# GNN stack on eight cores: layer 2 divides its softmax on VectorE behind the product with the values, GpSimd no longer takes 1 off x, and the job lists are written anew

## The chip, the cores and the metric

One Trainium2 chip, 8 cores. Each core works alone on 8 units of two graphs (128 graphs in all), with the same program. The metric is the device time of the slowest core in microseconds (us). TensorE multiplies matrices into PSUM banks, ScalarE (ACT) evaluates functions and copies, VectorE (DVE) does elementwise work and reductions, GpSimd (POOL) does elementwise work too, and the sync engine's queue (SP) issues the transfers.

## The reference

Four layers, each on `h = relu(layernorm(x))` and each added to `x`. The second layer is the one that is changed:

```
# x is 128 graphs x 128 nodes x 256 features; layernorm has no weights
x = x + L0(relu(layernorm(x)))      # two MLPs, two graph attentions
x = x + L1(relu(layernorm(x)))      # 4-head graph attention, below
x = x + L2(relu(layernorm(x)))      # 4-head dot-product attention, output has a bias bo
x = x + L3(relu(layernorm(x)))      # bilinear attention

def L1(x, adj, W, a):               # H = 4 heads of 64 features
    Wh = einsum("bnf,hfd->bhnd", x, W)
    e = leaky_relu(ei[:, :, :, None] + ej[:, :, None, :])   # ei, ej = Wh . a
    e = where(adj > 0, e, MASK)
    att = softmax(e, axis=-1)
    h = einsum("bhij,bhjd->bhid", att, Wh)
    return elu(h)                   # max(h, 0) + min(exp(h), 1) - 1
```

## The kernel before

A unit is two graphs; `x[u]` stays in SBUF as 128 nodes by 512 numbers from the load to the store. Each engine has a hand-written list of jobs in fixed order, such as `bp(3, 1, 0)`: job, unit, layer, graph. Semaphores link the lists: a job waits for what it reads, and the engine stands still until that is there, whatever comes behind it in its list. Two tables say where things lie: `BANK_JOBS` gives the 8 PSUM banks their jobs in order, and `PAGE_TILES` gives 53 SBUF pages of 128x512 their tenants in order; `room` makes a writer wait until the tenant before has been read for the last time. So all four layers of eight units are interleaved, and only these lists and tables set the order.

The names used below, with their lines in the kernel before. Layer 0: `dots` (L1065) multiplies the values with the attention vectors, `diag` (L1072) puts the sums on a diagonal, `s1`/`s2` (L504, L545) spread them over the bank; `elu_u` (L1087, L1089) and `elu_f` (L1099) are its elu; `m2_lo` (L1110) ends the split of an input, `h2` is the product that needs it. Every layer has `stats` (L1015 to L1019) on VectorE, `rstd` (L1291, L1293) on GpSimd and `normalise` (L1024) on VectorE, and then transposes (L418) on TensorE; layer 1 (the second) calls them `b_stats(u, 1)` and so on, the third `b_stats(u, 2)`, the fourth `c_...`. The second layer's chain is: `rows_3` (L1148), `s_l1` (L584, L585) the scores, `b_lrelu`, `b_less_max` (L1152), `b_exp` (L839, with the sums of the rows), `b_inverse` (L1161), `b_norm` (L1316, GpSimd: a 128x512 tile times the inverses, one for each graph), `bp` (L418, transposes), `b_pt` (L847), `v_l1` (L599, the product with the values), `b_e` (L852, the exponential of the bank), `elu` (L1172, L1175). `x1_less_1` (L1321) is a pass of GpSimd over `x` that takes 1 off, for the -1 of elu. The third layer divides in the same `b_norm` and adds its bias with `out_bias` (L1329).

Of the kernel before, what the change touches and what calls it, by code (L numbers as in the profile page):

```python
# [1406 lines left out]
```

## Time and profile before

| | before |
|---|---|
| median of 3 runs | 350.01 us (349.89 to 350.13) |
| the profiled execution | 350.37 us, of which the slowest core's span is 348.6 us |
| spans of the cores | 346.7 to 348.6 us |
| granted TensorE clock, mean | 0.996 to 1.000 of full speed |
| busy: PE, DVE, ACT, POOL | 326.5, 286.4, 262.5, 115.7 us |

A span runs from the first to the last instruction of a core. Busy time of an engine is the time in which at least one of its instructions runs; an instruction that is held up while it runs counts as busy for all of that time. All rows are of core 6, the slowest.

### The profile page before, as it was taken

Reading aid. Unit: us, or ns where it says so; the run is one execution under the profiler, and the core shown is the slowest. Engines: PE = TensorE matmul, PEld = TensorE weight load, DVE = VectorE, ACT = ScalarE, POOL = GpSimd, SP = SyncE. Lnnn points to the kernel's source line nnn. Section 1 sums busy time; section 2 is a strip of 40 time slices with the busy share of each in tenths; the row PEclk is TensorE's granted clock in tenths of the full one; section 3 lists DMA queues with packets and bytes.
Section 4 is the critical chain, followed back from the end, with each engine's and each line's share of the span. In section 5 each row is a group of like instructions: output and inputs, shape, how many; then the busy total and the mean of one; then the engine's idle time right before and its main releaser. Section 6 shows DMA issues by size and latency. Waiting matters only on the chain. (4 is left out here: it accounts for less than half of the span.)

```text
span 348.6 us, 7616 instructions; the slowest of 8 cores (346.7 to 348.6 us)
## 1 busy us (share of the span) xinstructions
PE 326.5 (94%) x2520; PEld 296.1 (85%) x2520; DVE 286.4 (82%) x779; ACT 262.5 (75%) x776; POOL 115.7 (33%) x154
## 2 busy tenths in 40 slices
...
DMA packets 5510, 10.53 MB, mean 30 GB/s; under 512 B 736, under 2 KB 864, under 8 KB 5472
## 3 DMA queue, kind: packets, MB, share of 16 engines
...
## 5 line engine op out<-in xcount | busy, mean ns | idle before, releaser
L1316 POOL TENSOR_TENSOR page<-page,stat 128x512 f32<-128x512 f32 x32 | 35.3, 1106 | 66.6 <-DVE stat L1161 36.7
L418 PE MATMUL bank<-ident,page 128*128 128x128 f32 x336 | 49.7, 276 | 6.8 <-DVE page L1024 3.0
L418 PEld LDWEIGHTS bank<-ident,page 128*128 128x128 f32 x336 | 38.2, 141 | 13.1 <-DVE page L1024 4.6
L407 PE MATMUL bank<-page_f32r,mlp_w_hi 128*128 128x256 f32 x128 | 38.0, 297 | 2.8 <-DVE page_f32r L1040 2.8
L1291 POOL TENSOR_TENSOR stat<-stat,eps_t 128x2 f32<-128x2 f32 x32 | 9.4, 293 | 85.1 <-DVE stat L1019 85.1
L408 PE MATMUL bank<-page_f32r,mlp_w_hi 128*128 128x256 f32 x128 | 36.1, 282 | 0.0
L409 PE MATMUL bank<-page_f32r,mlp_w_lo 128*128 128x256 f32 x128 | 36.1, 282 | 0.0
L1024 DVE TENSOR_SCALAR page<-x,stat 128x256 f32<-128x256 f32 x64 | 28.5, 489 | 6.0 <-POOL stat L1293 5.9
L1306 POOL TENSOR_TENSOR page<-page,stat 128x256 f32<-128x256 f32 x16 | 10.7, 671 | 57.5 <-DVE stat L1081 57.5
L407 PEld LDWEIGHTS bank<-page_f32r,mlp_w_hi 128*128 128x128 f32 x128 | 24.4, 191 | 3.6 <-DVE page_f32r L1040 3.2
L407 PE MATMUL bank<-fc_w_hi,page_f32r 128*128 128x512 f32 x64 | 26.1, 409 | 0.0
L1293 POOL TENSOR_TENSOR stat<-stat,pow_t 128x2 f32<-128x2 f32 x32 | 25.2, 789 | 2.5
L839 ACT ACTIVATE page<-bank,stat 128x128 f32<-128x128 f32 x64 | 22.7, 381 | 4.5 <-DVE stat L1156 4.4
L409 PE MATMUL bank<-fc_w_hi,page_f32r 128*128 128x512 f32 x64 | 25.0, 391 | 0.0
L408 PE MATMUL bank<-fc_w_lo,page_f32r 128*128 128x512 f32 x64 | 25.0, 391 | 0.0
L839 ACT ACTIVATE page<-page,stat 128x128 f32<-128x128 f32 x64 | 24.9, 409 | 0.0
L408 PEld LDWEIGHTS bank<-page_f32r,mlp_w_hi 128*128 128x128 f32 x128 | 24.4, 191 | 0.1
L409 PEld LDWEIGHTS bank<-page_f32r,mlp_w_lo 128*128 128x128 f32 x128 | 24.4, 191 | 0.0
L1015 DVE BATCH_NORM_STATS2 stat<-x 128x6 f32<-128x256 f32 x64 | 23.7, 412 | 0.8 <-DMA x<-in_x 0.5
L1065 DVE SCALAR_TENSOR_TENSOR page<-page,fc_a 128x512 f32<-128x512 f32 x32 | 22.4, 737 | 0.9 <-ACT page L744 0.9
L847 ACT ACTIVATE page<-bank 128x512 f32<-128x512 f32 x32 | 18.9, 605 | 3.2 <-PE bank L418 3.2
L1099 DVE SCALAR_TENSOR_TENSOR page<-page 128x512 f32<-128x512 f32 x24 | 18.8, 789 | 0.1
...
## 6 DMA issues: line engine op xcount, KB each, us to landing
...
```

Of the source, the lines that this page charges most:

```text
L407: nc.tensor.matmul(psum, lhs[0], rhs[0], start=start, stop=False)
L408: nc.tensor.matmul(psum, lhs[0], rhs[1], start=False, stop=False)
L409: return nc.tensor.matmul(psum, lhs[1], rhs[0], start=False, stop=stop)
L418: last = nc.tensor.transpose(psum[:, i * P:(i + 1) * P], s, ident[:, :])
L839: last = nc.scalar.activation(z[:, h * N:(h + 1) * N], src[:, h * N:(h + 1) * N], ACT.Exp, bias=row_max(u)[:, g * HEADS + h:g * HEADS + h ...
L847: nc.scalar.activation(tile(f"bpt{l}", u, g), bank(f"{l}p", u, g)[:, :], ACT.Copy).then_inc(J[f"{l}p"].taken, 1)
L1015: last = nc.vector.bn_stats(st[:, g, :], src[:, g, :])
L1024: last = nc.vector.tensor_scalar(xn[:, g, :], src[:, g, :], mv[:, g, 0:1], rs[:, g:g + 1], ALU.subtract, ALU.mult)
L1065: last = nc.vector.scalar_tensor_tensor(out=unused[:, 0:a.shape[2]], in0=h, scalar=1.0, in1=a[:, k, :], op0=ALU.mult, op1=ALU.mult, accum_ ...
L1099: nc.vector.scalar_tensor_tensor(out=dst, in0=tile("e", u, k), scalar=-1.0, in1=rest, op0=ALU.add, op1=ALU.add).then_inc(elu_step("f", u, ...
L1293: return nc.gpsimd.tensor_tensor(rs, ve, pow_t[:, :], ALU.pow)
L1316: nc.gpsimd.tensor_tensor(z, z, spread(row_inv(u)[:, g * HEADS:(g + 1) * HEADS]), ALU.mult).then_inc(S[f"b{l}_norm"], 1)
```

## The change

In the second layer the exponentials are transposed and multiplied with the values undivided. `b_scale`, new on VectorE, divides behind the product: it reads the bank of the product and the inverses of both graphs and writes a new tile `bS`, and with that it gives the bank back. `b_e` and the former first half of `elu` (now `elu_max`) read `bS` in place of the bank. GpSimd's passes `b_norm(u, 1, g)` (16 of them) and `x1_less_1(u)` (8) are gone; `x` is 1 too high between the second layer and the third's bias, which the layernorm doesn't see, and `out_bias(0)` lowers the bias row by 1 once (a 128x256 pass). All lists and both tables are written anew: no job but those named is added or dropped.

```diff
@@ TensorE, bp
-                    pe.wait_ge(S[f"b{l}_norm"], at(u, G, g))
+                    pe.wait_ge(S["b1_exp" if l == 1 else "b2_norm"], at(u, G, g))
@@ ScalarE, b_e
-                    act.wait_ge(*full("1v", u))
+                    act.wait_ge(J["1v"].taken, at(u, 1, 0))
-                    nc.scalar.activation(tile("bE", u), bank("1v", u)[:, :], ACT.Exp).then_inc(S["b_e"], 1)
+                    nc.scalar.activation(tile("bE", u), tile("bS", u), ACT.Exp).then_inc(S["b_e"], 1)
@@ VectorE
-                def elu(u):
+                def b_scale(u):
+                    dve.wait_ge(*full("1v", u))
+                    dve.wait_ge(S["b1_inv_ready"], at(u, G, 1))
+                    room(dve, "bS", u)
+                    inv = row_inv(u).unsqueeze(2).to_broadcast([P, G * HEADS, HD])
+                    nc.vector.tensor_tensor(cols(tile("bS", u), G * HEADS), cols(bank("1v", u)[:, :], G * HEADS), inv, ALU.mult).then_inc(J["1v"].taken, 1)
+
+                def elu_max(u):
+                    dve.wait_ge(J["1v"].taken, at(u, 1, 0))
+                    nc.vector.scalar_tensor_tensor(out=flat(x[u]), in0=tile("bS", u), scalar=0.0, in1=flat(x[u]), op0=ALU.max, op1=ALU.add).then_inc(S["x1_max"], 1)
 
+                def elu(u):
                     dve.wait_ge(S["b_e"], at(u, 1, 0))
-                    dve.wait_ge(S["x1_less_1"], at(u, 1, 0))
-                    nc.vector.scalar_tensor_tensor(out=flat(x[u]), in0=bank("1v", u)[:, :], scalar=0.0, in1=flat(x[u]),
-                                                   op0=ALU.max, op1=ALU.add).then_inc(J["1v"].taken, 1)
-                    dve.wait_ge(*taken("1v", u))
+                    dve.wait_ge(S["x1_max"], at(u, 1, 0))
@@ GpSimd
-                def x1_less_1(u):
-
-                    pool.wait_ge(S["b1_xn_ready"], at(u, 1, 0))
-                    nc.gpsimd.tensor_tensor(x[u][:, :, :], x[u][:, :, :], minus1[:, :].unsqueeze(1).to_broadcast([P, G, F]), ALU.add) \
-                        .then_inc(S["x1_less_1"], 1)
@@ GpSimd, out_bias
                     if u == 0:
                         pool.wait_ge(rows_loaded, 16)
+                        links[0] += 1
+                        nc.gpsimd.tensor_tensor(o_b, o_b, minus1[:, :].to_broadcast([P, F]), ALU.add).then_inc(pool_link, 1)
+                        pool.wait_ge(pool_link, links[0])
@@ TensorE's list, its last lines
-                nodes(7, 2); g_c(6); bp(7, 2, 0); bp(7, 2, 1); s_c(5); v_l2(7); s_c(6); y_l2(7); h_c(5); p_c(5); h_c(6); y_c(4); x_c(7)
-                y_c(5); g_c(7); p_c(6); s_c(7); h_c(7); y_c(6); p_c(7); y_c(7)
+                p_c(4); h_c(5); bp(7, 2, 0); p_c(5); bp(7, 2, 1); y_c(3); v_l2(7); h_c(6); y_l2(7); y_c(4); s_c(6); y_c(5); x_c(7); g_c(7)
+                p_c(6); s_c(7); y_c(6); h_c(7); p_c(7); y_c(7)
```

GpSimd, where the first two units pass the second layer (L1316 is `b_norm`, L1321 `x1_less_1`, L1329 `out_bias`; in the kernel after, L1325 is `b_norm`, L1333 and L1335 are `out_bias`). Before:

```order
L1316 TENSOR_TENSOR page10<-page10,stat0 128x512
L1316 TENSOR_TENSOR page22<-page22,stat0 128x512
L1321 TENSOR_TENSOR x0<-x0,minus1 128x512
L1291 TENSOR_TENSOR stat0<-stat0,eps_t 128x2
L1293 TENSOR_TENSOR stat0<-stat0,pow_t 128x2
L1291 TENSOR_TENSOR stat1<-stat1,eps_t 128x2
L1293 TENSOR_TENSOR stat1<-stat1,pow_t 128x2
L1306 TENSOR_TENSOR page8<-page8,stat4 128x256
L1306 TENSOR_TENSOR page42<-page42,stat2 128x256
L1321 TENSOR_TENSOR x1<-x1,minus1 128x512
```

After:

```order
L1300 TENSOR_TENSOR stat0<-stat0,eps_t 128x2
L1302 TENSOR_TENSOR stat0<-stat0,pow_t 128x2
L1300 TENSOR_TENSOR stat1<-stat1,eps_t 128x2
L1302 TENSOR_TENSOR stat1<-stat1,pow_t 128x2
L1315 TENSOR_TENSOR page8<-page8,stat2 128x256
L1333 TENSOR_TENSOR rows<-rows,minus1 128x256
L1335 TENSOR_TENSOR x0<-x0,rows 128x512
L1325 TENSOR_TENSOR page30<-page30,stat0 128x512
```

The 128x512 passes of the second layer have gone out of GpSimd's queue; what is left there of that size belongs to the third and fourth layers, and one short pass over the bias row has come.

VectorE, near the end, where the last unit leaves the second layer (in the kernel before: L1172 and L1175 are `elu(7)`, L1192 adds the third layer's result, L1024 normalises). Before:

```order
L1172 SCALAR_TENSOR_TENSOR x7<-bank6,x7 128x512
L1175 SCALAR_TENSOR_TENSOR x7<-page5,x7 128x512
L1192 TENSOR_TENSOR x6<-bank2,x6 128x512
L1015 BN_STATS stat6<-x6 128x6 x2
L1017 MEMSET carrier 128x1
L1019 BN_AGGR stat6<-stat6 128x2 x2
L1015 BN_STATS stat7<-x7 128x6 x2
L1017 MEMSET carrier 128x1
L1019 BN_AGGR stat7<-stat7 128x2 x2
L1212 TENSOR_REDUCE stat4<-page7 128x2
L1024 TENSOR_SCALAR page43<-x5,stat5 128x256 x2
L1024 TENSOR_SCALAR page25<-x7,stat7 128x256 x2
```

After (L1173 is `b_scale(7)`, L1177 `elu_max(7)`, L1182 `elu(7)`, L1199 adds the third layer's result):

```order
L1173 TENSOR_TENSOR page43<-bank2,stat7 128x512
L1177 SCALAR_TENSOR_TENSOR x7<-page43,x7 128x512
L1223 RECIPROCAL stat3<-stat3 128x2
L1199 TENSOR_TENSOR x6<-bank7,x6 128x512
L1182 SCALAR_TENSOR_TENSOR x7<-page24,x7 128x512
L1015 BN_STATS stat6<-x6 128x6 x2
L1017 MEMSET carrier 128x1
L1019 BN_AGGR stat6<-stat6 128x2 x2
L1015 BN_STATS stat7<-x7 128x6 x2
L1017 MEMSET carrier 128x1
L1019 BN_AGGR stat7<-stat7 128x2 x2
L1024 TENSOR_SCALAR page27<-x6,stat6 128x256 x2
```

Two passes stand where one stood ahead of the half of elu that needs ScalarE's exponential; the addition for unit 6 has moved between them, and the normalising of unit 6 has moved ahead of that of unit 7.

ScalarE, at the start, behind the first product of unit 0 (before: L719 copies a weight, L724 is `xt_hi`, L733 `m1`, L739 `m1_hi`; after, one less each). Before:

```order
L739 ACTIVATE page27_f32r_76<-page22 128x512
L719 ACTIVATE fc_w_hi<-page3 128x512
L724 ACTIVATE page25_f32r_74<-bank3 128x512
L733 ACTIVATE page24<-bank2,vectors 128x256 x2
L719 ACTIVATE fc_w_hi<-page4 128x512
```

After:

```order
L738 ACTIVATE page27_f32r_76<-page22 128x512
L718 ACTIVATE fc_w_hi<-page3 128x512
L718 ACTIVATE fc_w_hi<-page4 128x512
L723 ACTIVATE page25_f32r_74<-bank3 128x512
L718 ACTIVATE fc_w_hi<-page5 128x512
L732 ACTIVATE page24<-bank2,vectors 128x256 x2
```

One weight's copy has moved ahead of `xt_hi(1)`, and a second one ahead of `m1(0, 1)`.

## Rows read from the trace of the kernel before

**Rows 1.** The page's busy times of the engines.

```profile
PE 326.5 (94%) x2520; PEld 296.1 (85%) x2520; DVE 286.4 (82%) x779; ACT 262.5 (75%) x776; POOL 115.7 (33%) x154
```

**Rows 2.** Stretches: length, busy PE, PEld, DVE, ACT, POOL, clock, DMA share, GB/s.

```profile
20.00:240.00 220.00, 211.47 (x1595) 191.88 (x1594) 203.14 (x546) 177.95 (x510) 66.51 (x82) 1.00 0.06 18
335.00:348.60 13.60, 8.70 (x55) 6.67 (x53) 3.85 (x7) 4.20 (x11) 2.48 (x3) 0.95 0.21 78
```

**Rows 3.** Waits of TensorE, by what ended them: total us, times, longest.

```profile
PE bank L418 <- DVE page L1024: 3.0, 4, 1.0
...
PE bank L407 <- DVE page_f32r L1110: 1.7, 1, 1.7
...
PE bank L418 <- POOL page L1316: 0.8, 2, 0.5
```

**Rows 4.** Groups by form: count, then busy us and mean ns.

```profile
L1316 POOL TENSOR_TENSOR page<-page,stat 128x512 f32<-128x512 f32 x32 | 35.3, 1106 | 66.6 <-DVE stat L1161 36.7 <-DVE stat L1165 29.8
...
L1321 POOL TENSOR_TENSOR x<-x,minus 128x512 f32<-128x512 f32 x8 | 9.3, 1164 | 0.8 <-DVE page L1024 0.8
...
L1180 DVE TENSOR_TENSOR page<-bank,rows 128x512 f32<-128x512 f32 x8 | 5.4, 679 | 0.2 <-PE bank L409 0.2
```

**Rows 5.** Single lines of VectorE: count, duration in ns min/median/max.

```profile
L1099 DVE SCALAR_TENSOR_TENSOR page<-page x24: 659/680/1531, 37.5 to 275.6; 128x512 f32<-128x512 f32 x24
...
L1172 DVE SCALAR_TENSOR_TENSOR x<-bank,x x8: 664/682/692, 101.4 to 306.3; 128x512 f32<-128x512 f32 x8
...
L1175 DVE SCALAR_TENSOR_TENSOR x<-page,x x8: 691/692/1024, 102.2 to 307.0; 128x512 f32<-128x512 f32 x8
```

**Rows 6.** Timeline at 91 to 96 us: start, length, engine, line; [idle before].

```profile
91.73 1.52 DVE L1065 SCALAR_TENSOR_TENSOR page<-page,fc_a 128x512 f32<-128x512 f32 x1
...
92.67 1.48 POOL L1321 TENSOR_TENSOR x<-x,minus 128x512 f32<-128x512 f32 x1
...
93.19 1.52 DVE L1065 SCALAR_TENSOR_TENSOR page<-page,fc_a 128x512 f32<-128x512 f32 x1
...
95.37 0.39 PE L407 MATMUL bank<-hand_w_hi,page_f32r 128*128 128x256 f32 x1 [1.72 <-DVE page_f32r L1110]
```

**Rows 7.** Timeline at 158 to 163 us, the same columns.

```profile
158.17 2.09 POOL L1316 TENSOR_TENSOR page<-page,stat 128x512 f32<-128x512 f32 x2 [0.95 <-DVE stat L1165]
...
159.28 1.25 DVE L1065 SCALAR_TENSOR_TENSOR page<-page,rows 128x256 f32<-128x256 f32 x1
...
162.34 0.28 PE L545 MATMUL bank<-mask_gt,ident_bf 128*128 128x256 bf16 x1 [0.40 <-DVE page L1072]
```

**Rows 8.** Timeline at 197 to 199 us.

```profile
197.57 1.03 POOL L1321 TENSOR_TENSOR x<-x,minus 128x512 f32<-128x512 f32 x1
197.61 1.14 DVE L1148 TENSOR_SCALAR row_pair<-row_pair,head_s,head 128x256 fp32r<-128x256 f32 x1
...
198.81 0.39 PE L584 MATMUL bank<-mask_gt,ident_bf 128*128 128x512 bf16 x1 [0.35 <-DVE row_pair L1148]
```

**Rows 9.** Timeline at 255 to 261 us.

```profile
255.90 1.15 POOL L1321 TENSOR_TENSOR x<-x,minus 128x512 f32<-128x512 f32 x1 [0.85 <-DVE page L1024]
...
256.08 1.25 DVE L1065 SCALAR_TENSOR_TENSOR page<-page,rows 128x256 f32<-128x256 f32 x1
...
257.78 0.42 DVE L1065 SCALAR_TENSOR_TENSOR page<-page,rows 128x256 f32<-128x256 f32 x1
...
260.42 0.28 PE L545 MATMUL bank<-mask_gt,ident_bf 128*128 128x256 bf16 x1 [0.81 <-DVE page L1072]
```

**Rows 10.** Timeline at 305 to 311 us, the last unit between second and third layer.

```profile
305.63 0.60 ACT L852 ACTIVATE page<-bank 128x512 f32<-128x512 f32 x1 [1.11 <-PE bank L599]
306.26 0.69 DVE L1172 SCALAR_TENSOR_TENSOR x<-bank,x 128x512 f32<-128x512 f32 x1 [1.02 <-ACT page L852]
...
310.63 0.82 POOL L1293 TENSOR_TENSOR stat<-stat,pow_t 128x2 f32<-128x2 f32 x1
```

**Rows 11.** Timeline at 14 us, the start.

```profile
13.46 0.83 ACT L733 ACTIVATE page<-bank,vectors 128x256 f32<-128x256 f32 x2
...
14.18 0.64 ACT L719 ACTIVATE fc_w_hi<-page 128x512 fp32r<-128x512 f32 x1
...
14.54 0.39 PE L407 MATMUL bank<-page_f32r,mlp_w_hi 128*128 128x256 f32 x1 [1.65 <-DVE page_f32r L1040]
```

More of the change, by code:

```diff
@@ L947, in _ @@
+                b_pt(7, 2, 1); heads_hi(7); pt_c(4); h_c(6); pt_c(5); lrelu_c(6); x_c(7); exp_c(6); g_c(7); pt_c(6); lrelu_c(7); exp_c(7)
+                h_c(7); pt_c(7)
             @block.vector
@@ L1231, in _ @@
-                dots(2, 0, 1); elu_f(1, 1); out1_lo(1, 0); less_max(0, 1); weight_lo(0, 13); xt_lo(4); inverse(0, 1); diag(2, 0)
-                out1_lo(1, 1); dots(3, 0, 0); a_normalise(6); dots(3, 0, 1); less_max(2, 0); diag(3, 0); m2_lo(1); weight_lo(0, 14)
-                inverse(2, 0); elu_u(0, 2); xt_lo(5); elu_f(0, 2); xt_lo(6); less_max(3, 0); dots(1, 1, 0); y0(0); inverse(3, 0)
-                b_stats(0, 1); elu_u(2, 0); dots(1, 1, 1); b_normalise(0, 1); diag(1, 1); elu_u(2, 1); bx_lo(0, 1); elu_f(2, 0)
@@ L1239, in _ @@
-                b_stats(0, 2); b_stats(1, 1); less_max(4, 0); less_max(2, 1); b_normalise(0, 2); b_normalise(1, 1); m2_lo(3); inverse(4, 0)
-                inverse(2, 1); xt_lo(7); bx_lo(1, 1); bx_lo(0, 2); dots(3, 1, 0); f_split(1); dots(3, 1, 1); rows_2(1); diag(3, 1)
-                rows_3(1); dots(5, 0, 0); b_less_max(1, 0); less_max(3, 1); dots(5, 0, 1); diag(5, 0); v_bias(0); b_inverse(1, 1, 0)
-                b_less_max(1, 1); elu_u(2, 2); inverse(3, 1); b_max2(0, 0); b_inverse(1, 1, 1); b_max2(0, 1); b_inverse(0, 2, 0)
@@ L1251, in _ @@
-                elu_u(5, 1); bx_lo(2, 2); y_l2(1); elu_f(5, 1); out1_lo(5, 0); out1_lo(5, 1); dots(6, 0, 1); y0(4); elu(3); c_stats(1)
-                b_stats(3, 2); b_stats(4, 1); diag(6, 0); b_max2(2, 0); b_max2(2, 1); b_normalise(4, 1); m2_lo(5); b_inverse(2, 2, 0)
-                b_normalise(3, 2); bx_lo(4, 1); b_inverse(2, 2, 1); less_max(6, 0); c_normalise(1); f_split(4); dots(5, 1, 0); rows_2(4)
-                dots(5, 1, 1); inverse(6, 0); diag(5, 1); rows_3(4); v_bias(2); dots(7, 0, 0); b_less_max(4, 0); b_less_max(4, 1)
@@ L1255, in _ @@
-                less_max(5, 1); b_inverse(4, 1, 0); heads_lo(2); dots(7, 0, 1); bx_lo(3, 2); diag(7, 0); inverse(5, 1); y_l2(2)
-                b_inverse(4, 1, 1); x_c_lo(1); elu_u(6, 0); c_stats(2); less_max(7, 0); elu_u(5, 2); elu_f(6, 0); elu_u(6, 1); elu_f(5, 2)
-                out1_lo(6, 0); elu_f(6, 1); elu(4); b_stats(4, 2); b_max2(3, 0); inverse(7, 0); out1_lo(6, 1); v_bias(3); b_max2(3, 1)
-                y0(5); b_stats(5, 1); b_normalise(4, 2); b_inverse(3, 2, 0); elu_u(7, 0); b_normalise(5, 1); b_inverse(3, 2, 1); m2_lo(6)
@@ L1259, in _ @@
-                elu_f(7, 0); bx_lo(4, 2); bx_lo(5, 1); out1_lo(7, 0); elu_u(7, 1); f_split(5); dots(6, 1, 0); dots(6, 1, 1); rows_2(5)
-                rows_3(5); diag(6, 1); heads_lo(3); elu_f(7, 1); b_less_max(5, 0); b_less_max(5, 1); out1_lo(7, 1); less_max(6, 1); y_l2(3)
-                b_inverse(5, 1, 0); inverse(6, 1); c_normalise(2); b_inverse(5, 1, 1); c_stats(3); c_normalise(3); x_c_lo(2); elu_u(6, 2)
-                elu_f(6, 2); m2_lo(7); elu(5); x_c_lo(3); y0(6); b_stats(5, 2); b_stats(6, 1); b_max2(4, 0); b_max2(4, 1); b_normalise(6, 1)
@@ new lines, in _ @@
+                out1_lo(0, 0); weight_lo(0, 11); out1_lo(0, 1); weight_lo(0, 12); elu_u(1, 0); weight_lo(0, 13); dots(2, 0, 0); a_stats(6)
+                a_normalise(5); m1_lo(3, 0); m2_lo(0); m1_lo(3, 1); dots(2, 0, 1); elu_u(1, 1); xt_lo(4); dots(0, 1, 0); elu_f(1, 0)
+                dots(0, 1, 1); elu_f(1, 1); diag(0, 1); diag(2, 0); out1_lo(1, 0); out1_lo(1, 1); less_max(0, 1); dots(3, 0, 0)
+                less_max(2, 0); inverse(0, 1); dots(3, 0, 1); a_normalise(6); diag(3, 0); xt_lo(5); inverse(2, 0); m2_lo(1); a_stats(7)
@@ new lines, in _ @@
+                less_max(3, 0); elu_u(0, 2); inverse(3, 0); a_normalise(7); elu_f(0, 2); dots(1, 1, 0); xt_lo(6); dots(1, 1, 1); y0(0)
+                diag(1, 1); b_stats(0, 1); elu_u(2, 0); less_max(1, 1); b_normalise(0, 1); m1_lo(4, 0); elu_f(2, 0); elu_u(2, 1)
+                m1_lo(4, 1); inverse(1, 1); bx_lo(0, 1); elu_f(2, 1); elu_u(3, 0); f_split(0); out1_lo(2, 0); elu_f(3, 0); rows_2(0)
+                rows_3(0); weight_lo(0, 14); out1_lo(2, 1); elu_u(3, 1); b_less_max(0, 0); b_less_max(0, 1); out1_lo(3, 0); xt_lo(7)
@@ new lines, in _ @@
+                b_inverse(0, 1, 0); dots(4, 0, 0); m1_lo(5, 0); m1_lo(5, 1); elu_f(3, 1); b_inverse(0, 1, 1); elu_u(1, 2); b_scale(0)
+                out1_lo(3, 1); elu_f(1, 2); elu_max(0); elu(0); b_stats(0, 2); y0(1); b_stats(1, 1); m2_lo(2); b_normalise(0, 2)
+                b_normalise(1, 1); m2_lo(3); bx_lo(1, 1); dots(2, 1, 0); dots(2, 1, 1); f_split(1); bx_lo(0, 2); diag(2, 1); dots(3, 1, 0)
+                rows_2(1); rows_3(1); less_max(2, 1); dots(3, 1, 1); diag(3, 1); dots(4, 0, 1); inverse(2, 1); b_less_max(1, 0); m1_lo(6, 0)
@@ new lines, in _ @@
+                b_max2(0, 0); diag(4, 0); b_less_max(1, 1); dots(5, 0, 0); less_max(3, 1); b_inverse(0, 2, 0); b_inverse(1, 1, 0); v_bias(0)
+                dots(5, 0, 1); b_max2(0, 1); diag(5, 0); less_max(4, 0); inverse(4, 0); inverse(3, 1); b_inverse(1, 1, 1); b_scale(1)
+                elu_max(1); b_inverse(0, 2, 1); elu(1); b_stats(1, 2); less_max(5, 0); elu_u(2, 2); folded(0, 1); inverse(5, 0)
+                b_normalise(1, 2); m1_lo(6, 1); elu_f(2, 2); elu_u(4, 0); elu_u(3, 2); elu_u(4, 1); bx_lo(1, 2); elu_f(4, 0); elu_f(3, 2)
@@ new lines, in _ @@
+                heads_lo(0); y0(2); b_stats(2, 1); out1_lo(4, 0); elu_f(4, 1); b_normalise(2, 1); b_max2(1, 0); y_l2(0); out1_lo(4, 1)
+                y0(3); b_max2(1, 1); c_stats(0); bx_lo(2, 1); b_stats(3, 1); elu_u(5, 0); m2_lo(4); f_split(2); b_inverse(1, 2, 0)
+                b_normalise(3, 1); rows_2(2); elu_f(5, 0); rows_3(2); v_bias(1); bx_lo(3, 1); dots(4, 1, 0); b_inverse(1, 2, 1)
+                dots(4, 1, 1); b_less_max(2, 0); f_split(3); m1_lo(7, 0); rows_2(3); diag(4, 1); dots(6, 0, 0); b_inverse(2, 1, 0)
@@ new lines, in _ @@
+                m1_lo(7, 1); b_less_max(2, 1); elu_u(5, 1); rows_3(3); dots(6, 0, 1); out1_lo(5, 0); elu_f(5, 1); b_inverse(2, 1, 1)
+                less_max(4, 1); diag(6, 0); b_less_max(3, 0); b_less_max(3, 1); inverse(4, 1); c_normalise(0); b_scale(2); elu_max(2)
+                out1_lo(5, 1); elu(2); b_inverse(3, 1, 0); b_stats(2, 2); heads_lo(1); elu_u(4, 2); b_normalise(2, 2); less_max(6, 0)
+                elu_f(4, 2); b_inverse(3, 1, 1); y_l2(1); b_scale(3); c_stats(1); bx_lo(2, 2); y0(4); elu_max(3); elu(3); m2_lo(5)
@@ new lines, in _ @@
+                b_inverse(4, 1, 1); diag(7, 0); v_bias(3); y_l2(2); c_stats(2); out1_lo(6, 0); elu_u(5, 2); b_max2(3, 0); out1_lo(6, 1)
+                b_max2(3, 1); elu_f(5, 2); b_scale(4); b_inverse(3, 2, 0); elu_max(4); y0(5); elu(4); less_max(7, 0); b_stats(4, 2)
+                b_stats(5, 1); m2_lo(6); b_normalise(4, 2); b_normalise(5, 1); inverse(7, 0); c_normalise(2); b_inverse(3, 2, 1)
+                bx_lo(5, 1); dots(6, 1, 0); x_c_lo(1); f_split(5); dots(6, 1, 1); rows_2(5); diag(6, 1); rows_3(5); bx_lo(4, 2); heads_lo(3)
@@ new lines, in _ @@
+                less_max_c(0); less_max(6, 1); b_less_max(5, 0); x_c_lo(2); b_less_max(5, 1); y_l2(3); inverse(6, 1); c_stats(3)
+                elu_u(7, 0); v_bias(4); c_normalise(3); elu_f(7, 0); elu_u(7, 1); out1_lo(7, 0); b_inverse(5, 1, 0); b_inverse(5, 1, 1)
+                elu_f(7, 1); b_scale(5); elu_max(5); b_max2(4, 0); out1_lo(7, 1); elu(5); inverse_c(0); b_stats(5, 2); b_inverse(4, 2, 0)
+                elu_u(6, 2); b_max2(4, 1); elu_f(6, 2); b_normalise(5, 2); m2_lo(7); y0(6); b_stats(6, 1); bx_lo(5, 2); b_inverse(4, 2, 1)
@@ new lines, in _ @@
+                less_max_c(1); b_normalise(6, 1); x_c_lo(3); dots(7, 1, 0); inverse_c(1); bx_lo(6, 1); dots(7, 1, 1); diag(7, 1); f_split(6)
+                rows_2(6); rows_3(6); less_max(7, 1); b_max2(5, 0); b_less_max(6, 0); inverse(7, 1); heads_lo(4); b_less_max(6, 1)
+                b_inverse(6, 1, 0); v_bias(5); y_l2(4); b_max2(5, 1); b_inverse(5, 2, 0); c_stats(4); elu_u(7, 2); c_normalise(4)
+                b_inverse(6, 1, 1); elu_f(7, 2); b_inverse(5, 2, 1); b_scale(6); elu_max(6); elu(6); b_stats(6, 2); y0(7); b_stats(7, 1)
```

208 lines of the change are left out of this document (95 added, 113 removed), and 153 rows, old and new, of tables (BANK_JOBS, PAGE_TILES, names).

## The prediction

> **What bounds the kernel now.** I read the page's busy times first. TensorE is busy for 326.5 us of a span of 348.6, VectorE for 286.4, ScalarE for 262.5, and GpSimd for only 115.7 [rows 1]. The change gives TensorE neither more nor fewer instructions, so all it can touch is TensorE's idle time, 22.1 us. The table by stretch says where that lies: 8.5 us between 20 and 240 us, where VectorE is busy for 203.1 of 220 us and has hardly more air than TensorE, and 4.9 us in the last 13.6 us, where unit 7's chain of single steps runs out and nothing else is left [rows 2]. The rest is the start and many short waits. Then I read TensorE's waits: the long ones end with VectorE's lines, and the passes of GpSimd that the change removes hardly stand there: L1316 released TensorE late for 0.8 us in all, twice [rows 3]. Both times were at the third layer's passes; the job lists show that no transposes of the second layer waited for theirs. So the short-cut past GpSimd saves no wait that TensorE has.
>
> What the passes do cost stands in VectorE's own durations. The timeline at 93 us shows it: a `dots` instruction of the form that takes 680 ns elsewhere, which starts while GpSimd passes over `x`, takes 1.52 us, and so does the one before it, which met a pass of `b_norm` [rows 6] (for the 680 ns see the like form L1099 in [rows 5]). An instruction of GpSimd and some of VectorE's hold each other up. The two add 1.7 us ahead of `m2_lo`, and the product `h2(2)` behind that waits 1.72 us, TensorE's longest wait between the start and the end [rows 3, 6].
>
> **The change part by part.** All terms are for the profiled execution, 350.37 us.
>
> (a) GpSimd loses 16 of the 32 passes of L1316 (1106 ns each) and all 8 of L1321 (1164 ns), 27.0 us in all [rows 4], and gains one pass of half that size (0.6 us, by halves of the same row). On its own account that is worth nothing, as the queue is two thirds idle. Its worth is what VectorE no longer loses. I went through the trace record by record: 13 instructions of VectorE were lengthened by these 24 passes, from a 1.32 us one at 90.5 us to a 1.01 us one at 271.3 us, by 8.1 us together over the quick quarter of their forms. What of it reached TensorE I read at the places where its next wait for VectorE follows in the same chain: 1.7 us of the wait at 95.4 [rows 6], 0.40 at 162.3 [rows 7], 0.35 at 198.8 [rows 8] and 0.81 at 260.4 [rows 9], together 3.2 us, or 0.4 of the 8.1. The other 4.9 us lie beside other work. Term: -3.2. Bounds: 0, if other passes fall there instead, and -8.1.
>
> (b) VectorE gains `b_scale` 8 times. No such instruction is in the trace; the nearest row is L1180, which also reads a bank and a row in SBUF, 679 ns [rows 4]. That is 5.4 us. Its cover is the time in which VectorE waits anyway, 17 of the 220 us [rows 2]; I let the same 0.4 through to TensorE as in (a): +2.2. Bounds: 0, and with no cover +5.4.
>
> (c) `elu_max` read a bank before (L1172: 664 to 692 ns) and reads a page now. The nearest row is L1175, median 692 ns with one of 1024; L1099, of the same kind, goes up to 1531 ns [rows 5]. The free durations differ by 10 ns; the lengthenings, at L1175's rate, come to 0.4 us, of which I let 0.2 through. Term: +0.2, with the bounds under the rival "new collisions". The Trainium skill, in "SBUF — State Buffer", section "Who interferes with whom", says that a VectorE instruction with two SBUF inputs contends with a GpSimd instruction that reads SBUF, that the one with at most one such input does not, and that the later one is blocked in full. By that rule this step takes a safe instruction and exposes it; L1172 never lengthened and L1175 sometimes did, so the trace agrees.
>
> (d) ScalarE's `b_e` reads a page and not a bank: nothing. It starts behind `b_scale`. In unit 7's chain 0.60 us of L852 and two passes of 0.69 us stood between product and statistics, with one addition behind them [rows 10]; now `b_scale` 0.68, `elu_max` 0.69, the addition 0.68 and `elu` 0.69 stand in a row, with `b_e` hidden beside them: +0.1. Unit 7's rstd also stands behind that of unit 6 now, which held the engine for about 1 us (0.82 us of it in L1293 [rows 10]); it is nearly done when unit 7's statistics are ready: +0.2. This chain ends the kernel, so it counts in full: +0.3 (bounds 0 and +1.3).
>
> (e) The lists. At the start a second weight's copy (0.64 us) stands ahead of `xt_hi(1)`, for which, through `xt_lo(1)` (L1040), TensorE waits 1.65 us at 14.5 us [rows 11]: +0.4 (0 to +0.6). At the end the last jobs are mixed otherwise: more filling stands ahead of `y_l2(7)`, `h_c(5)` and `h_c(6)` among it, in gaps in which TensorE waited. Behind it the chain is as long as before, since its steps are the same. Worth 0 at TensorE's end. In the middle, `xt(7)`, `m1(6, 0)` and others have moved forward, which gives more to do while unit chains wait, and a second-layer tile is free for its transposes a reciprocal and a 1.1 us pass earlier, 16 times. Of TensorE's 8.5 idle us between 20 and 240 us, 2.4 are already counted in (a); of the 6.1 left I take a quarter, -1.5. This is the weakest term: nothing in the trace prices an order that didn't run. Its bounds are +2.5 and -4.
>
> Sum: 350.37 - 3.2 + 2.2 + 0.2 + 0.3 + 0.4 - 1.5 = 348.8 us. The profiled execution was 0.36 us above the median of 350.01, so the forecast for the median is **348.4 us**.
>
> **The rivals.**
> *VectorE becomes the bound (slower).* The 5.4 us of `b_scale` and `elu_max`'s collisions have no cover, because VectorE is busy for 92% of the stretch already [rows 2], and what the removed passes cost was mostly beside the path. Then +5.4, +0.4, (d) and (e)'s start +0.7, less 3.2, on the median: 353.3, and with half the cover 350.4. It decides as soon as more than 0.55 of the added 5.8 us reaches TensorE while the lists give nothing. For it: VectorE's share and the long list of waits for it. Against it: by the count VectorE's whole busy time falls, 286.4 + 5.4 + 0.4 - 8.1 = 284.1 us.
> *New collisions.* `elu_max` meets a pass of 1.1 us each time: +8 us on VectorE, +3.3 at TensorE, and 351.5. By the skill's rule, named above, that is the worst case, and it needs a pass of GpSimd at each of the eight; L1175 met one in eight. I count it with the first rival.
> *No change.* Relief and addition cancel and the lists give nothing: -3.2 + 2.2 + 0.2 + 0.7, so 349.9 and within 0.2% of before.
> *The lists fill the idle time.* All of the 8.1 us count, or the middle's idle time falls by half: 345 to 347.
>
> **How the numbers follow.** Chances: forecast 0.40 (347.2 to 349.6), slower by the first two rivals 0.27 (350.7 to 353.3), no change 0.17, lists 0.16. The range of 345.3 to 351.6 leaves out the ends of the first and the last. A measurement here tells 0.2%, 0.7 us, from no change. Faster than 349.3: 0.16 and most of 0.40, so 0.53; within: 0.19; slower: 0.28.
>
> **What the profile after would show.** VectorE's busy time at 283 to 286 us and GpSimd's at 88 to 91; L1099's and the `dots` means nearer their medians; `b_scale` at 680 ns and never longer; no wait over 1 us for `m2_lo`'s split in the middle; TensorE busy for the same 326 us, with 20 to 240 holding under 8 idle us; 14 to 15 us from `y_l2(7)` to the last product. I am wrong if VectorE's busy time rises by over 2 us, if the passes left meet it more often than before, or if TensorE's waits grow behind jobs whose place the lists changed.

## The result

The changed kernel takes 347.45 us (median of 7 runs, 345.60 to 348.29). The median of the kernel before is now 351.4 us: its seven runs are the three shown ahead of the prediction (350.01 us), three new ones of 351.4 to 351.85 us, and one of 385.03 us in a second, slower state, which the ratio leaves out. The ratio is 0.9886, 95% interval 0.9856 to 0.9917, so it is faster by 1.1%, or 4 us. A second set of rounds gave 0.9881 (0.9848 to 0.9914). The forecast was 348.4 us with a range of 345.3 to 351.6, and a fall of 1.6 us; the fall was two and a half times that. The profiled execution took 346.73 us, and its eight cores have spans of 343.2 to 344.4 us.

The time came near the forecast, but the term for the added division was too low and the one for the lists far too low, and these two errors pull in opposite directions. That is what the experiments below are about.

### The profile page after: what moved, and what is told of

Read it like the earlier page. It is cut to its first block and busy times, and to the rows that moved or that the text cites. A ratio compares the mean times of both kernels' runs of the same rounds, so it can differ in the third digit from the quotient of the medians.

```text
span 343.7 us, 7610 instructions; the slowest of 8 cores (343.2 to 344.4 us)
## 1 busy us (share of the span) xinstructions
PE 328.0 (95%) x2520; PEld 299.0 (87%) x2520; DVE 287.4 (84%) x787; ACT 263.9 (77%) x776; POOL 92.6 (27%) x131
## 5 line engine op out<-in xcount | busy, mean ns | idle before, releaser
L417 PE MATMUL bank<-ident,page 128*128 128x128 f32 x336 | 50.2, 277 | 3.0 <-DVE page L1024 1.9
L417 PEld LDWEIGHTS bank<-ident,page 128*128 128x128 f32 x336 | 38.8, 142 | 8.1 <-DVE page L1024 3.8
L406 PE MATMUL bank<-page_f32r,mlp_w_hi 128*128 128x256 f32 x128 | 38.0, 297 | 3.4 <-DVE page_f32r L1040 3.4
L407 PE MATMUL bank<-page_f32r,mlp_w_hi 128*128 128x256 f32 x128 | 36.1, 282 | 0.0
L1024 DVE TENSOR_SCALAR page<-x,stat 128x256 f32<-128x256 f32 x64 | 31.0, 526 | 5.7 <-POOL stat L1302 5.7
L1315 POOL TENSOR_TENSOR page<-page,stat 128x256 f32<-128x256 f32 x16 | 11.8, 737 | 68.3 <-DVE stat L1081 68.3
L406 PEld LDWEIGHTS bank<-page_f32r,mlp_w_hi 128*128 128x128 f32 x128 | 24.4, 190 | 4.3 <-DVE page_f32r L1040 4.0
L1302 POOL TENSOR_TENSOR stat<-stat,pow_t 128x2 f32<-128x2 f32 x32 | 26.5, 828 | 2.5
L1325 POOL TENSOR_TENSOR page<-page,stat 128x512 f32<-128x512 f32 x16 | 17.9, 1117 | 33.2 <-DVE stat L1165 33.2
L406 PE MATMUL bank<-fc_w_hi,page_f32r 128*128 128x512 f32 x64 | 26.0, 406 | 0.1
L407 PE MATMUL bank<-fc_w_lo,page_f32r 128*128 128x512 f32 x64 | 25.1, 391 | 0.0
L407 PEld LDWEIGHTS bank<-page_f32r,mlp_w_hi 128*128 128x128 f32 x128 | 24.4, 191 | 0.1
L1099 DVE SCALAR_TENSOR_TENSOR page<-page 128x512 f32<-128x512 f32 x24 | 17.2, 721 | 0.0
```

Of the source, the lines that this page charges most:

```text
L406: nc.tensor.matmul(psum, lhs[0], rhs[0], start=start, stop=False)
L407: nc.tensor.matmul(psum, lhs[0], rhs[1], start=False, stop=False)
L417: last = nc.tensor.transpose(psum[:, i * P:(i + 1) * P], s, ident[:, :])
L1024: last = nc.vector.tensor_scalar(xn[:, g, :], src[:, g, :], mv[:, g, 0:1], rs[:, g:g + 1], ALU.subtract, ALU.mult)
L1099: nc.vector.scalar_tensor_tensor(out=dst, in0=tile("e", u, k), scalar=-1.0, in1=rest, op0=ALU.add, op1=ALU.add).then_inc(elu_step("f", u, ...
L1302: return nc.gpsimd.tensor_tensor(rs, ve, pow_t[:, :], ALU.pow)
```

## The profile after

Where no other core is named, the rows of after are those of core 7, the slowest. Nearly all its lines have moved up by one against before in TensorE's part of the kernel and ScalarE's (L418 is L417 now, L407 is L406).

The busy times, which answer to [rows 1]:

```profile
PE 328.2 (95%) x2520; PEld 299.4 (87%) x2520; DVE 287.4 (83%) x787; ACT 263.7 (77%) x776; POOL 92.2 (27%) x131
```

GpSimd lost 23.5 us. VectorE didn't fall to 284 us but rose by 1.0. TensorE's rise of 1.7 us isn't work: its count is the same. Most of it is the choice of the core, as the eight cores lie at 326.1 to 328.1 us before and at 327.3 to 328.2 us after, and core 0 is even lower after. The columns are those of [rows 2]:

```profile
20.00:240.00 220.00, 217.16 (x1641) 198.11 (x1640) 204.68 (x562) 182.89 (x528) 54.43 (x71) 1.00 0.05 16
330.00:335.00 5.00, 3.33 (x20) 2.69 (x19) 1.98 (x4) 2.23 (x7) 1.85 (x2) 0.77 0.28 105
```

Between 20 and 240 us TensorE is idle for 2.84 us, where before it was idle for 8.53 [rows 2]. That stretch alone holds 5.7 us, more than the whole gain (4.8 us on core 0 of both). From 330 to 335 us the granted clock is 0.77 of full, where before kept 1.00 on all cores; on core 3 it is 0.66, and only core 6 kept 1.00. The same products take longer at that clock.

TensorE's waits, which answer to [rows 3]:

```profile
PE bank L406 <- DVE page_f32r L1040: 3.4, 2, 2.0
PE bank L417 <- DVE page L1024: 2.4, 4, 0.9
PE bank L480 <- POOL pow_t L1294: 1.9, 1, 1.9
PE bank L406 <- DVE page_f32r L1214: 1.4, 1, 1.4
PE bank L544 <- DVE page L1072: 0.8, 1, 0.8
```

The 1.7 us wait for L1110 has gone from the head of the list, as forecast; what is left lies at the start (L1040, L1294), at the end (L1214) and in short waits for L1024. Between 20 and 305 us on core 0 the longest waits before were for `norm`, the attention of the first layer (L1306, 1.8 us), L1110 (1.7) and L1072 (1.6); after, they are 0.2, 0.2 and 0.9.

VectorE's groups by form (count, then busy us and mean ns):

```profile
L1024 DVE TENSOR_SCALAR page<-x,stat 128x256 f32<-128x256 f32 x64 | 31.0, 526 | 5.7 <-POOL stat L1302 5.7
...
L1099 DVE SCALAR_TENSOR_TENSOR page<-page 128x512 f32<-128x512 f32 x24 | 17.2, 722 | 0.0
...
L1182 DVE SCALAR_TENSOR_TENSOR x<-page,x 128x512 f32<-128x512 f32 x8 | 5.8, 719 | 0.4
L1177 DVE SCALAR_TENSOR_TENSOR x<-page,x 128x512 f32<-128x512 f32 x8 | 5.6, 705 | 0.2
L1173 DVE TENSOR_TENSOR page<-bank,stat 128x512 f32<-128x512 f32 x8 | 5.5, 686 | 1.5 <-PE bank L598 1.3
```

L1173 is the new division, 8 times 686 ns. L1024 (the normalising pass) had a mean of 489 ns before and has 526 now; L1099 fell from 789 to 722; the two forms of `dots`, which were to fall, stayed at 734 (737 before) and went from 470 to 485. Counted record by record, as in the prediction, VectorE's lengthenings are 14.8 us now against 19.2. The passes that stay on GpSimd lengthen VectorE by 14.8 us, where before they did so by 11.1: in the new lists they lie more often beside an instruction of VectorE that they hold up. So the relief is 4.4 us and not 8.1.

TensorE's jobs, taken from the traces by their order, show where the time is gained (us, before on core 0 and after on core 0):

```
                                    before   after
h1(0,0) to m1(4,0)                    45.3    43.9
m1(4,0) to v_l1(7)                   239.5   235.7
v_l1(7) to the last product, y_c(7)   40.7    41.8
```

The first 1.4 us come ahead of 62 us, while the second layer's first removed pass stood at 90 us: no new operation has run by then. The last stretch is 1.1 us longer. It is 40.6 us on core 6 of after, the one whose clock stayed at 1.00.

## Experiments

The ratios are to the kernel before in the same rounds, and 1% is 3.5 us. "Slower than the changed kernel" is the difference to its ratio of 0.9881; such a difference is uncertain by 1.3 to 1.5 us, and e4 to e7 and e8 to e10 ran on two other chips, each beside the kernel before. The three stretches of the section above, read in the same way in each variant's trace, are much steadier, and what follows leans on them too (us, core 0):

```
                  h1(0,0) to m1(4,0)   m1(4,0) to v_l1(7)   v_l1(7) to y_c(7)
before                  45.3                 239.5                40.7
e1_ops                  45.3                 241.2                40.8
e5_late_exp             45.3                 240.2                40.9
e2_lists                43.9                 284.4                41.5
after                   43.9                 235.7                41.8
e3_idle                 44.1                 241.6                40.4
e7_idle_same            44.1                 238.6                40.4
e4_double               43.9                 239.1                42.3
e10_double_off          43.9                 238.5                41.9
e6_fill                 43.9                 235.7                40.6
```

**The operations alone.** `e1_ops` has the new operations in the lists of before. Its core, besides the functions of the change:

```diff
-"bpt1": lambda: [full("1v", u)],
+"bpt1": lambda: [full("1v", u) if k == 0 else (S["b_full"], at(u, 1, 0))],   # the copy uses this page
-dots(2, 1, 1); elu(0); diag(2, 1)
+dots(2, 1, 1); b_scale(0); elu_max(0); elu(0); diag(2, 1)      (so for each unit; b_e as before)
```

> The new operations in the order of before: GpSimd's 24 passes on the second layer are gone, VectorE divides behind the product and takes the maximum from the copy, but the lists of all engines and the tables of banks and pages are those of before (the copy lies in a page that unit's P^T had). The result is the same. Theory (the gain is the lists'): this comes out within 1 us of before, since the profile after shows passes left on GpSimd meeting VectorE more and the relief (4.4 us of VectorE's time) is smaller than the 5.5 us that the division adds; TensorE idle in 20 to 240 us stays near 8.5 us. Rival (the gain is that of GpSimd's passes): 2.5 to 4 us faster than before, with TensorE idle in 20 to 240 us down to 3 to 5 us. The prediction's own terms for it, without the lists: 0.5 us faster.

Measured: 1.0081 (1.0052 to 1.0110), 2.8 us slower than before, 7 us slower than the changed kernel. Neither the theory's "within 1 us" nor the rival's gain. The loss lies in the middle stretch, which takes 241.2 to 243.1 us over the cores. Its profile gives the count of the prediction's terms (a) to (c) in pure form, as the lists don't move the passes that stay:

```profile
PE 328.1 (93%) x2520; PEld 298.2 (85%) x2520; DVE 284.8 (81%) x787; ACT 262.1 (74%) x776; POOL 90.3 (26%) x131
```

VectorE's busy time is 284.8 us against a forecast of 284.1, and the lengthenings fall from 19.2 to 11.2 us, 8.0 against 8.1. The waits that the prediction named are shorter too: on core 0 TensorE waits no longer for L1110, and for L1072 0.4 us in place of 1.6. In spite of that it is slower. ScalarE's longest wait says why (us in total, times, longest):

```profile
ACT page L852 <- DVE page L1173: 17.6, 8, 3.2
```

`b_e`, which read the product's bank before (4.9 us of waiting in all), now waits for VectorE's division, 2.2 us each time, and everything behind it in ScalarE's list waits too. Timeline of core 4 at 250 us (start, length, engine, line; idle before):

```profile
249.50 0.68 DVE L1173 TENSOR_TENSOR page<-bank,stat 128x512 f32<-128x512 f32 x1
250.22 0.63 ACT L852 ACTIVATE page<-page 128x512 f32<-128x512 f32 x1 [2.27 <-DVE page L1173]
...
251.23 0.83 ACT L858 ACTIVATE page<-bank,vectors 128x256 f32<-128x256 f32 x2
...
252.12 0.39 PE L616 MATMUL bank<-mask_ne,ident_bf 128*128 128x512 bf16 x1 [2.42 <-ACT page L858]
```

The division stands behind other passes in VectorE's list; `b_e` waits 2.27 us for it; `query(4)` (L858) is late behind `b_e`; and TensorE waits 2.42 us for `query(4)`. In the kernel before the same product stood ready behind a gap of 0.25 us. In all TensorE waits 3.4 us for L858 in e1_ops and 0.9 us in before.

**One place mended.** `e5_late_exp` moves `b_e` in ScalarE's list and nothing else:

```diff
-e2(6, 2); b_e(5); x_c(3); query(4); g_c(1)
+e2(6, 2); x_c(3); query(4); b_e(5); g_c(1)      (units 0 to 6, by one to four jobs)
```

> The new operations in the lists of before (as e1_ops), with one thing moved in ScalarE's list: the exponent of the page (b_e) stands one to four jobs later for the units 0 to 6, so that ScalarE does other jobs while VectorE divides. The result is the same. Theory (the new operations gain by themselves, and e1_ops lost it as ScalarE waited 17.6 us for the divided page in front of other jobs): 3 to 5 us faster than e1_ops, 0 to 2 us faster than before. Rival (only the full set of new lists makes the gain): within 1 us of e1_ops, 2 to 3 us slower than before.

Measured: 1.0028 (1.0004 to 1.0052). That is 1.9 us faster than e1_ops, so ScalarE's stall cost 1 to 2 us (1.0 in the middle stretch of core 0, more on other cores), but still 1.0 us slower than before and 5.2 us slower than the changed kernel. `b_e` still waits 5.8 us for the division. The theory's 3 to 5 us was too much, and "0 to 2 us faster than before" is refuted: the operations alone, in lists made for others, gain nothing. The wait for L1110 is gone here too, but TensorE waits 2.3 us for `norm` and 3.3 us for L1024 between 20 and 305 us, where before had 1.8 and 1.2. Between 20 and 240 us TensorE is idle for 8.2 us here (core 0), 7.7 on the same core of before and 2.8 on the same core of after:

```profile
20.00:240.00 220.00, 211.78 (x1602) 192.66 (x1601) 199.55 (x549) 178.72 (x514) 48.75 (x67) 1.00 0.05 17
```

**The lists alone.** `e2_lists` has the old operations in the lists and tables of after, with two units' reciprocals a little earlier.

```diff
 def b_norm(u, l, g): ...            (on GpSimd for both layers again)
 def x1_less_1(u): ...               (again)
-b_scale(0); out1_lo(3, 1); elu_f(1, 2); elu_max(0); elu(0)
+out1_lo(3, 1); elu_f(1, 2); elu(0)
```

> The old operations (GpSimd's passes b_norm and x1_less_1 of the second layer are there again, and no division on VectorE) in the order of after, with after's tables of banks and pages; two of the inverses stand a little earlier on VectorE, as the old operations need. The result is the same. Theory (the gain is the lists'): 2 to 4 us faster than before, 2.4 us of it ahead of 62 us. Rival (the gain is that of GpSimd's passes): within 1 us of before, or slower, since the lists of after leave no time for the old chain from the sums to the product.

Measured: 1.126 (1.122 to 1.130), 44 us slower than before. Both sides missed by far. TensorE's first wait names the larger part:

```profile
PE bank L417 <- POOL page L1318: 29.7, 12, 4.5
```

L1318 is `b_norm`. In after's lists the second layer's transposes stand right behind the exponents, where no pass of GpSimd fits between. The granted clock is also lower, 0.949 to 0.966 on the cores, where after has 0.99. All of the loss lies in the middle stretch, 284.4 us. The first stretch is 43.9 us, as in after: its 1.4 us are the lists' alone, and the old operations have them too. The 3.8 us of the middle can't be parted by swapping either half: the division behind the product brings nothing there by itself, and these lists can't bear the old chain. Whether lists written anew for the old operations would have gained as much was not tried.

**What the passes cost GpSimd's neighbours.** `e3_idle` and `e7_idle_same` put idle passes where the removed ones stood, 48 and 32 of them:

```diff
+def idle(u, k):
+    pool.wait_ge(*((S["b1_xn_ready"], at(u, 1, 0)) if k == 2 else (S["b1_inv_ready"], at(u, G, k))))
+    for _ in range(2):
+        links[0] += 1
+        nc.gpsimd.tensor_tensor(pairs(spare[:, :]), pairs(spare[:, :]), spread(spare_s[:, :]), ALU.mult).then_inc(pool_link, 1)
+        pool.wait_ge(pool_link, links[0])
```

e7_idle_same has one pass in place of two for k = 1 and k = 2.

> The changed kernel, with GpSimd doing 48 passes of 128x256 on a spare tile at the places in its list, and behind the waits, where the 24 removed passes stood; nothing reads them, so no engine waits for their result. The result is the same. It tells what the removed passes cost by being on GpSimd at all (holding VectorE up, and the passes queued behind them), without their place in the chain. The prediction's term: 3.2 us slower than the changed kernel. Theory (the gain is the lists'): 1 to 2 us slower than the changed kernel (4.4 us of VectorE's time at a share of 0.4). If the passes were all of the gain: 4 us, as slow as before.

> As e3_idle, with 32 idle passes on GpSimd in place of 48, which makes 23.6 us, as much as the 24 removed passes took (23.3 us). The result is the same. The prediction's term: 3.2 us slower than the changed kernel. If the whole gain is the passes' time on GpSimd: 3.5 to 4.5 us slower than the changed kernel, no faster than before. If e3_idle's 6.5 us came from its surplus over the removed passes: under 2 us.

Measured: e3_idle 1.0064 (1.0038 to 1.0090), 6.4 us slower than the changed kernel; e7_idle_same 0.9957 (0.9941 to 0.9974), 2.7 us slower. The idle passes of e7 made 24.2 us:

```profile
L1334 POOL TENSOR_TENSOR spare<-spare,spare_s 128x256 f32<-128x256 f32 x32 | 24.2, 755 | 36.4 <-DVE stat L1162 31.6 <-DVE page L1025 4.0
```

(The 23.3 us of the expectation were GpSimd's net fall; the removed passes themselves made 27.0.) The prediction's 3.2 us for the removal are near this 2.7, but not by its working: VectorE's lengthenings grow by 3.0 us here, not by 8.1. The middle stretch is 2.9 us longer in e7 and 5.9 us in e3, and the end 1.4 us shorter in both, as the clock of core 0 didn't fall there. For e3 the loss has outgrown the prediction's kind of reason. VectorE's lengthenings grow to 19.1 us (from 14.8; 17.8 in e7), and TensorE also waits for GpSimd's own passes, which are queued behind the idle ones. TensorE's waits in e3_idle:

```profile
PE bank L407 <- DVE page_f32r L1041: 3.9, 2, 2.1
PE bank L418 <- POOL page L1318: 3.1, 4, 1.4
PE bank L481 <- POOL pow_t L1297: 2.1, 1, 2.1
PE bank L418 <- POOL page L1328: 2.0, 2, 1.0
```

L1318 and L1328 are `norm` and `b_norm`: 5.1 us, where after has 0.2 us for `norm` and none for `b_norm`; in e7 they are 2.2 us. GpSimd is busy for 37% of the span in e3, but its queue has an order, and a pass in it delays the next one that someone waits for.

**What VectorE's added time costs.** `e4_double` does the division twice, the second waiting for the first; `e10_double_off` has eight passes of that size off the chain, which read x in place of the bank:

```diff
 e4:  + nc.vector.tensor_tensor(cols(tile("bS", u), ...), cols(bank("1v", u)[:, :], ...), inv, ALU.mult)      (once more)
 e10: + nc.vector.tensor_tensor(cols(spare[:, :], ...), cols(flat(x[u]), ...), inv, ALU.mult)      (behind b_stats(u, 2))
```

> The changed kernel with the division done twice, the same pass into the same page, one behind the other: 8 more passes of 0.68 us, 5.5 us more on VectorE and 0.7 us more in each chain from the product to x. The result is the same. It measures what VectorE's added time costs. The prediction's term (a share of 0.4 reaches the end): 2.2 us slower than the changed kernel. If VectorE had become the bound: 5.5 us. If the division is covered by the new lists: under 0.7 us.

> The changed kernel with 8 further passes of 128x512 on VectorE, as e4_double has, but off the chain: each multiplies x by the inverse sums into a spare tile right behind b_stats(u,2), where the chain waits for GpSimd's root. The result is the same. It tells whether the 4.4 us that e4_double lost come from VectorE's time or from the chain. If from VectorE's time: 3 to 4.5 us slower than the changed kernel. If from the chain alone: under 1.5 us slower.

Measured: e4_double 1.0008 (0.9989 to 1.0027), 4.5 us slower than the changed kernel for 5.5 us of work; e10_double_off 0.9969 (0.9945 to 0.9993), 3.1 us slower for 5.3 us of work.

```profile
L1176 DVE TENSOR_TENSOR page<-bank,stat 128x512 f32<-128x512 f32 x8 | 5.5, 692 | 0.3
L1173 DVE TENSOR_TENSOR page<-bank,stat 128x512 f32<-128x512 f32 x8 | 5.5, 687 | 1.5 <-PE bank L598 1.3
```

By the ratios 0.6 of what VectorE does off the chain reaches the end, and 0.8 of what it does in the chain, each uncertain by about 1.4 us. By the stretches of core 0 it is 2.9 us of 5.3 off the chain (0.55) and 3.9 us of 5.5 in it (0.7), of which 0.5 us lie behind `v_l1(7)`. Either way the 0.4 of the prediction was too low for passes in these lists. Both were measured in after's lists, which leave VectorE less air than before's did; what the same passes cost in before's lists was not measured.

**The granted clock at the end.** `e6_fill` gives TensorE something to do in the last gaps:

```diff
-s_c(6); y_c(5); x_c(7); g_c(7); p_c(6); s_c(7)
+s_c(6); y_c(5); fill(3); x_c(7); fill(4); g_c(7); p_c(6); fill(2); s_c(7)
+def fill(n):
+    pe.wait_ge(*taken("2y", UNITS - 1))
+    for _ in range(n):
+        nc.tensor.matmul(bank("3y", UNITS - 1)[:, 0:P], ident[:, :], ident[:, :], start=True, stop=True)
```

> The changed kernel with nine 128x128 products of ident with itself on TensorE in the idle time of the last stage (three ahead of the transposes of unit 7's third layer, four ahead of g_c(7), two ahead of s_c(7)), into a bank that its last job overwrites. The result is the same. Theory (the granted clock falls behind 330 us since TensorE has gaps there, and this costs 1.1 us on the way from y_l2(7) to the last product): granted clock 1.00 in 330 to 340 us, g_c(7) back at 1.7 us from 2.3, 0.5 to 1 us faster than the changed kernel. Rival (the clock falls for another reason, or falls anyway): g_c(7) stays at 2.3 us, 0 to 0.5 us slower.

Measured: 0.9841 (0.9818 to 0.9863), 1.4 us faster than the changed kernel. In after, on core 3, the clock falls while `g_c(7)` runs; its products grow from 0.29 to 0.41 us:

```profile
330.86 0.29 PE L408 MATMUL bank<-page_f32r,bil_w_lo 128*128 128x256 f32 x1
...
331.93 0.41 PE L408 MATMUL bank<-page_f32r,bil_w_lo 128*128 128x256 f32 x1
```

The stretches of core 3, of after first and of e6_fill below it (the columns of [rows 2]):

```profile
325.00:330.00 5.00, 3.15 (x20) 2.29 (x19) 3.38 (x11) 1.24 (x4) 0.90 (x2) 1.00 0.00 0
330.00:335.00 5.00, 4.22 (x23) 3.83 (x24) 1.21 (x3) 1.37 (x6) 1.84 (x2) 0.66 0.29 108
```

```profile
325.00:330.00 5.00, 4.72 (x34) 4.23 (x33) 2.63 (x9) 0.96 (x3) 0.90 (x2) 1.00 0.00 0
330.00:335.00 5.00, 4.46 (x37) 4.08 (x37) 2.16 (x5) 2.23 (x7) 1.85 (x2) 1.00 0.29 108
```

In after TensorE was busy for 3.15 of the 5 us ahead of the fall; with the filling it is busy for 4.72, the clock stays at 1.00, and the twelve products of `g_c(7)` take 1.7 us again in place of 2.5. The last stretch is 40.6 us on all eight cores, where seven of after's have 41.7 or 41.8. The theory holds, and this 1.1 to 1.2 us is a firmer figure than the 1.4, whose uncertainty is as large as itself. Without the filling the fall isn't certain: core 6 of after kept 1.00 from 330 to 340 us, and so did all cores of e3_idle and six of e7_idle_same, with a last stretch of 40.4 to 40.6 us. What decides it on a core stays open.

**The start.** `e8_fill_both` adds six such products behind xt(1) to e6_fill; `e9_warm_after` puts warm(0,1) of the changed kernel back behind xt(0):

```diff
 e8: -xt(1); m1(1, 0)
     +xt(1); warm(0, 2); m1(1, 0)
 e9: -warm(0, 0); warm(0, 1); xt(0); m1(0, 0)
     +warm(0, 0); xt(0); warm(0, 1); m1(0, 0)
```

> As e6_fill, and six more products of ident with itself in the idle time of the start, between xt(1) and m1(1,0). The result is the same. In the changed kernel 2 of 8 cores showed a granted clock of 0.63 to 0.67 in 16 to 20 us, where before showed 1.00, and their first h1 began 1.3 us later than on the others; a run's time is that of its slowest core. Theory (these gaps cost the slowest core 1 us): granted clock 1.00 in 12 to 20 us on every core, 0.5 to 1 us faster than e6_fill. Rival (the late cores are late by the transfers of the weights): no faster than e6_fill.

> The changed kernel with one thing of the new list undone: TensorE's second group of idle products, warm(0,1), stands again behind xt(0), as before. The result is the same. If the new place makes the clock fall on some cores at 16 to 20 us: 0 to 1 us faster than the changed kernel, with no core at 0.65 there. If it is of no account: within 0.5 us of the changed kernel and the same two of eight cores late.

Measured: e8 0.9871 (0.9831 to 0.9911), no better than e6_fill (0.9841); e9 0.9908 (0.9874 to 0.9942), no better than the changed kernel (0.9881). In both a core still has a clock of 0.60 to 0.65 in the first 20 us (core 4 of e8 at 8 to 12 us, core 6 of e9 at 16 to 20 us). The theory falls: neither the place of warm(0,1) nor that gap is by itself what makes a core late, and one trace of each can't tell whether fewer cores are. Why single cores run at the lower clock there stays open.

**The changed kernel again**, beside its variants:

> The changed kernel again, on the chip and in the rounds of its variants, as their measure: 3.5 to 4 us faster than before by either theory.

Measured: 0.9881 (0.9848 to 0.9914), 4.2 us faster.

## Why the prediction came near, by its steps

**(a) Removed passes, -3.2 us.** With before's lists the working held: VectorE's relief is 8.0 us of the 8.1 counted, and the waits for L1110 and L1072 that the term was read from shrank by 2.9 us on core 0 (e1_ops). In the changed kernel the relief is 4.4 us, since the passes that stay meet VectorE more often (14.8 us, 11.1 before). That e7_idle_same shows 2.7 us for such passes in the new lists is near 3.2 by luck, as it comes from other collisions and from waits for GpSimd. The prediction had no term for the passes queued behind the removed ones on GpSimd; e3_idle shows 5 us of waits of that kind once the queue holds enough.

**(b) `b_scale`, +2.2 us.** The duration was right (686 ns against 679, never lengthened: 674 to 693). The share of 0.4 was wrong. It was taken from scattered lengthenings, while these eight passes stand in the chain that ends with `x`. Measured in the new lists: 0.7 to 0.8 of it, so +3.9 to +4.5 us for a like step. This is the term for the operations that was mis-sized.

**(c) `elu_max`, +0.2 us.** It was held up once, for 0.13 us; its mean is 705 ns, and the rival "new collisions" (+3.3 us) didn't come. The timeline of after at 215 us (start, length, engine, line) shows how the two passes meet GpSimd from either side:

```profile
214.59 0.69 DVE L1177 SCALAR_TENSOR_TENSOR x<-page,x 128x512 f32<-128x512 f32 x1
214.76 1.42 POOL L1325 TENSOR_TENSOR page<-page,stat 128x512 f32<-128x512 f32 x1 [8.81 <-DVE stat L1165]
215.19 0.69 DVE L1114 SCALAR_TENSOR_TENSOR x<-bank,x 128x512 f32<-128x512 f32 x1
215.79 0.93 DVE L1182 SCALAR_TENSOR_TENSOR x<-page,x 128x512 f32<-128x512 f32 x1
```

`elu_max` (L1177) was first and kept its 0.69 us, and GpSimd's pass behind it took 1.42 us where its mean is 1.12. `y0` (L1114), with one operand in a bank, ran through the same pass in 0.69 us. `elu` (L1182) came while the pass had 0.39 us to go and took 0.24 us longer than its free 0.69. The Trainium skill's rule in "SBUF — State Buffer", section "Who interferes with whom", has it so: with two inputs in SBUF the later one waits for the earlier. The trace agrees in who waits; what the later one loses, 0.24 us of 0.39 and 0.30 over the mean for an overlap of 0.52, is less than the whole overlap.

**(d) Unit 7's chain, +0.3 us.** It nearly stayed the same: from `v_l1(7)` to `bx(7,2)` it is 8.8 us before and 8.9 after. The step that the prediction passed over is `b_e` itself. It was costed at nothing as it "starts behind `b_scale`", but it has a queue behind it on ScalarE. In before's lists that cost 17.6 us of ScalarE's time and, by e5_late_exp, 1 to 2 us at the end. After's lists place it late enough; there ScalarE's waits for L1173 are no longer among its long ones.

**(e) The lists.** Start +0.4: `h1(0,0)` begins at 16.9 to 18.5 us on the cores of before and at 17.5 to 19.4 on those of after, but 1.4 us are gained from `h1(0,0)` to `m1(4,0)`. End 0: wrong, as the filling ahead of `y_l2(7)` was taken from the stretch behind it, where the granted clock then fell: +1.1 us, which e6_fill wins back. Middle -1.5: this is the step that failed most. The terms for the middle together (-2.4 of (a), +2.4 of (b) and (c), -1.5) let TensorE's idle time in 20 to 240 us fall by 1.5 us; it fell by 5.7 (4.8 on core 0). The operations in the old lists lost 1.0 us (e5) to 2.8 us (e1), so the lists, once the operations allow them, are worth 5 to 7 us; in the middle stretch alone it is 240.2 or 241.2 against 235.7 us, 4.5 to 5.5. The prediction's own bound for it was -4.

**The sum.** Forecast for operations, without lists: -0.5; measured +2.8, or +1.0 with `b_e` mended. Forecast for lists: -1.1; measured about -7, or -5. The errors of +1.5 to +3.3 us and -4 to -6 us cancel in part and leave 2.4 to 2.6 us: the kernel gained 4.0 to 4.2 us and not 1.6. That 348.4 lies within 1 us of 347.45 is luck beyond that, as the kernel before was itself slower in its new runs than the 350.01 that the sum started from.

**VectorE's busy time**, by which the prediction judged itself, is 287.4 and outside its 283 to 286, and GpSimd's is 92.2 and outside its 88 to 91; "the passes left meet it more often" was named as a way to be wrong, and it came. TensorE's idle time "under 8 us" held by far, the wait for `m2_lo`'s split went as forecast, and 14 to 15 us from `y_l2(7)` to the last product became 15.8.

Which of the list's many moves make the gain in the middle stretch, 3.8 us, wasn't parted, and so the mechanism of the larger part stays open. The waits say this much: the operations removed the one for L1110 (gone in e1_ops and e5_late_exp too), and the one for `norm` went only with the new lists. That the old operations can't live in the new lists (e2_lists) shows only that the moves lean on the change.
